# Graph-network kernel: attention scores from restacked fp16 parts of q and k, s2 spread by transposes, reordered queues

## The edit

The keys and queries are drained as fp16 high and low parts (ScalarE writes the high part, VectorE the low) instead of fp32 by one engine each. SyncE spills both to a scratch in HBM and reads them back restacked: for each head, 96 rows hold (q_high, q_high, q_low) against (k_high, k_low, k_high). A unit's scores are then four fp16 matmuls of 96 rows x 128 columns in place of one fp32 product of 128 rows x 512 columns, and GpSimd's widening is gone. The scales of the q and k weights are chosen so that the product is the true score. In layer 2, s2 is spread by transposing a stride-0 broadcast column, in place of two fp16 products with an fp16 diagonal that VectorE built; GpSimd scales s1 and s2 and negates the maxima. The order of steps changes on every engine.

```diff
@@ -57,12 +57,22 @@
 H_SCALE, W_NORM = 64.0, 2048.0
-T_SCALE = V_SCALE = H_SCALE
-S2_SCALE = 16.0
+T_SCALE = H_SCALE
+V_SCALE = 1.0
+NORM_SCALES = (H_SCALE ** -2, 1.0, H_SCALE ** -2, 1.0)
 SCALED = ("A0", "w0v", "w1q", "w1k", "w1v", "w1o", "w2", "wa")
 SQUARES_MIN, SQUARES_MAX = 1e-36, 1e36
+QK_SQUARES_MIN, QK_SQUARES_MAX = 1e-16, 1e16
+K_PART, Q_PART = 0.5, 2 * HD ** -0.5
 PASSES = ((0, 0), (0, 1), (1, 0))
+Q_PARTS = (0, 0, 1)
+K_PARTS = (0, 1, 0)
+STACK = len(Q_PARTS) * HD
...
@@ -197,10 +204,9 @@
         normsq = sb("normsq", [P, GB])
         rnorm = sb("rnorm", [P, GB])
         v0 = sb("v0", [P, GB, D])
-        qT = [sb(f"qT{p}", [P, C, COLS]) for p in range(2)]
-        kT = sb("kT", [P, C, COLS])
-        k_wide = [sb(f"k_wide{p}", [P, C, GB, HQ, N]) for p in range(2)]
+        q, k = (sb(n, [P, C, 2, COLS], F16) for n in "qk")
+        q_spill, k_spill = ([nc.dram_tensor(f"{n}_spill{p}", [C, P, 2, COLS], F16).ap() for p in range(2)] for n in "qk")
+        q_stack, k_stack = ([sb(f"{n}_stack{p}", [STACK, C * HQ, COLS], F16) for p in range(2)] for n in "qk")
...
@@ -210,8 +216,7 @@
         probsT = sb("probsT", [P, 2, HQ, N])
         attT1 = pair("attT1", [P, C, COLS])
         hp = sb("hp", [P, GB, D + 2])
-        s2_cols = pair("s2_cols", [P, GB])
-        s2_eye = pair("s2_eye", [P, GB, N])
+        s_true = sb("s_true", [P, GB, 2])
         e_sum = sb("e_sum", [P, GB, N])
...
@@ -337,30 +348,69 @@
         @block.sync
         def _(sp):
-            def load(g):
+            @for_group
+            def load(g, _):
                 if counts(R0.drained.at(g.ahead(-2), 10)):
                     sp.wait_ge(R0.drained.sem, R0.drained.at(g.ahead(-2), 10))
                 sp.dma_start(x0[g.parity][:], x_groups[g.index()]).then_inc(x0_loaded[g.parity], 16)
-            def store(g):
+            @for_group
+            def store(g, _):
                 sp.wait_ge(x4_ready.sem, x4_ready.at(g, GB))
                 sp.dma_start(out_groups[g.index()], x3[g.parity][:]).then_inc(stored[g.parity], 16)
-            load(Group(0))
+            def spill(g, m, parts, spills, spilled, stacked, drained):
+                sp.wait_ge(R1[m].drained.sem, R1[m].drained.at(g, drained))
+                if counts(g.ahead(-1).times(16 * len(Q_PARTS))):
+                    sp.wait_ge(stacked[m], g.ahead(-1).times(16 * len(Q_PARTS)))
+                sp.dma_start(spills[g.parity][m], parts[:, m]).then_inc(spilled[m], 16)
+            def stack(g, m, spills, pieces, stacks, spilled, stacked):
+                sp.wait_ge(spilled[m], g.times(16, 16))
+                for r, part in enumerate(pieces):
+                    sp.dma_start(stacks[g.parity][r * HD:(r + 1) * HD, m * HQ:(m + 1) * HQ, :],
+                                 spills[g.parity][m].rearrange("(h d) i n -> i d h n", h=HQ)[part])\
+                        .then_inc(stacked[m], 16)
+            @for_group
+            def spill_keys(g, m):
+                spill(g, m, k, k_spill, k_spilled, k_stacked, 2)
+            @for_group
+            def spill_queries(g, m):
+                spill(g, m, q, q_spill, q_spilled, q_stacked, 3)
+            @for_group
+            def stack_keys(g, m):
+                stack(g, m, k_spill, K_PARTS, k_stack, k_spilled, k_stacked)
+            @for_group
+            def stack_queries(g, m):
+                stack(g, m, q_spill, Q_PARTS, q_stack, q_spilled, q_stacked)
+            load(Group(0), 0)
             for dst, src in FIRST_WEIGHTS:
                 sp.dma_start(dst, src).then_inc(first_weights_loaded, 16)
             for dst, src in WEIGHTS:
                 sp.dma_start(dst, src).then_inc(weights_loaded, 16)
             def iteration(i):
-                g = i.ahead(1)
-                if g.exists():
-                    load(g)
-                g = i.ahead(-LAST)
-                if g.exists():
-                    store(g)
+                g0, g1, g2, g3, g4, g5 = (i.ahead(-lag) for lag in range(LAST + 1))
+                stack_queries(g2, 0)
+                spill_keys(g2, 1)
+                store(g5, 0)
+                stack_keys(g2, 1)
+                spill_queries(g2, 1)
+                load(i.ahead(1), 0)
+                stack_queries(g2, 1)
+                spill_keys(g1, 0)
+                spill_queries(g1, 0)
+                stack_keys(g1, 0)
             iterations(iteration)
             for p in range(2):
...
@@ -485,10 +537,12 @@
             def scores(g, u):
                 m, b = divmod(u, GB)
                 fill(S, g, u)
-                pe.wait_ge(k_wide_ready.sem, k_wide_ready.at(g, m + 1))
-                pe.wait_ge(R1[m].drained.sem, R1[m].drained.at(g, 3))
-                last = mm(S.tensor[:], qT[g.parity][:, m, b * N:(b + 1) * N],
-                          k_wide[g.parity][:, m, b, :, :].rearrange("p h n -> p (h n)"), start=True, stop=True)
+                if b == 0:
+                    pe.wait_ge(k_stacked[m], g.times(16 * len(K_PARTS), 16 * len(K_PARTS)))
+                    pe.wait_ge(q_stacked[m], g.times(16 * len(Q_PARTS), 16 * len(Q_PARTS)))
+                for h in range(HQ):
+                    last = mm(S.tensor[:, h * N:(h + 1) * N], q_stack[g.parity][:, m * HQ + h, b * N:(b + 1) * N],
+                              k_stack[g.parity][:, m * HQ + h, b * N:(b + 1) * N], start=True, stop=True)
                 last.then_inc(S.filled.sem, 1)
             @for_group
@@ -527,10 +581,9 @@
                     turn(R2, g, step, xhat2, step)
                 elif step == 6:
                     fill(R2, g, 6)
-                    pe.wait_ge(s2_ready.sem, s2_ready.at(g, 3))
-                    for part in range(2):
-                        last = mm(R2.tensor[:], ones_half[:], s2_eye[part][:].rearrange("p b n -> p (b n)"),
-                                  start=(part == 0), stop=(part == 1))
+                    pe.wait_ge(s_ready.sem, s_ready.at(g, 1))
+                    for b in range(GB):
+                        last = transpose(R2.tensor[:, b * N:(b + 1) * N], s_true[:, b, 1:2].to_broadcast([P, N]), ident[:])
                     last.then_inc(R2.filled.sem, 1)
                 elif step < 6:
                     b = step - 2
@@ -560,46 +613,45 @@
             def iteration(i):
                 g0, g1, g2, g3, g4, g5 = (i.ahead(-lag) for lag in range(LAST + 1))
-                layer0(g1, 1)
-                layer2(g5, 6)
-                turn_probs(g4, 7)
+                values(g3, 0)
+                layer0(g1, 2)
                 values(g3, 1)
-                layer0(g1, 2)
+                weigh_values(g4, 6)
                 weigh_values(g4, 7)
                 turn1(g2, 0)
                 scores(g3, 3)
+                turn1(g2, 1)
+                layer0(g1, 3)
+                project_out(g4, 0)
+                layer2(g5, 7)
                 turn_probs(g3, 0)
-                layer0(g1, 3)
-                turn1(g2, 1)
-                project_out(g4, 0)
+                scores(g3, 4)
+                layer2(g5, 8)
+                keys(g2, 0)
+                layer0(g1, 4)
+                layer2(g5, 9)
+                project_out(g4, 1)
+                keys(g2, 1)
+                queries(g2, 0)
+                turn_probs(g3, 1)
+                layer0(g1, 5)
                 weigh_values(g3, 0)
-                scores(g3, 4)
-                layer2(g5, 7)
-                layer0(g1, 4)
-                turn_probs(g3, 1)
-                layer2(g5, 8)
-                project_out(g4, 1)
-                keys(g2, 0)
-                layer2(g5, 9)
-                weigh_values(g3, 1)
-                layer0(g1, 5)
                 scores(g3, 5)
-                queries(g2, 0)
                 turn_probs(g3, 2)
                 layer0(g1, 6)
+                layer3(g5, 0)
                 scores(g3, 6)
-                keys(g2, 1)
-                layer3(g5, 0)
+                weigh_values(g3, 1)
                 turn_probs(g3, 3)
+                layer3(g5, 1)
+                weigh_values(g3, 2)
                 scores(g3, 7)
-                layer3(g5, 1)
                 layer0(g1, 7)
-                weigh_values(g3, 2)
                 layer2(g4, 0)
                 queries(g2, 1)
                 turn_probs(g3, 4)
@@ -608,22 +660,23 @@
                 weigh_values(g3, 3)
                 scores(g2, 0)
+                turn_probs(g3, 5)
                 layer2(g4, 2)
-                turn_probs(g3, 5)
                 layer0(g1, 9)
                 layer2(g4, 3)
                 scores(g2, 1)
                 weigh_values(g3, 4)
+                turn_probs(g3, 6)
                 layer2(g4, 4)
-                turn_probs(g3, 6)
                 layer0(g0, 0)
                 layer2(g4, 5)
                 weigh_values(g3, 5)
-                values(g2, 0)
                 scores(g2, 2)
-                weigh_values(g3, 6)
+                layer0(g0, 1)
+                layer2(g4, 6)
+                turn_probs(g3, 7)
...
@@ -672,9 +725,20 @@
```

(160 more changed lines are left out.)

80 lines of the change are left out of this document (45 added, 35 removed).

## The program it belongs to

```python
def layer1(x, adj, Wq, bq, Wk, bk, Wv, bv, Wo, bo):          # H, HD = 8, 32
    q = (x @ Wq + bq).reshape(b, n, H, HD)
    k = (x @ Wk + bk).reshape(b, n, H, HD)
    v = (x @ Wv + bv).reshape(b, n, H, HD)
    scores = einsum('bqhd,bkhd->bhqk', q, k) / sqrt(HD)
    scores = scores + (1.0 - adj)[None, None, :, :] * -1e9
    attn = softmax(scores, axis=-1)
    return einsum('bhqk,bkhd->bqhd', attn, v).reshape(b, n, d) @ Wo + bo

def layer2(x, W, a, beta, mask):
    h = x @ W
    s1, s2 = h @ a[:F, 0], h @ a[F:, 0]
    e = leaky_relu(s1[:, :, None] + s2[:, None, :], 0.2) * mask
    att = softmax(e, axis=2)
    return elu(att @ h + beta * h)
```

## The kernel as it stood

| | before |
|---|---|
| measured time, median of 3 | 1551.16 us |
| the profiled execution's own time | 1547.9 us |
| its span on the core | 1545.9 us |
| PE busy (TensorE matmuls) | 1442.2 us, 93% |
| DVE busy (VectorE) | 1287.4 us, 83% |
| ACT busy (ScalarE) | 1036.6 us, 67% |
| POOL busy (GpSimd) | 1078.9 us, 70% |
| queue 1 (all loads and stores) | 36.12 MB, 7.4% of 16 engines' span |
| chain that ended last | PE 77%, DVE 10%, issue 6%, ACT 4%, POOL 2% |

### Profiler output for the unedited kernel

The page is one execution under the profiler, slowest core; times in us unless marked ns, Lnnn a source line. Parts: engine busy times, 40 slices in busy tenths (PEclk is TensorE's granted clock), DMA queues, the critical chain, the costliest instruction groups (busy, mean ns, idle before and its releaser), DMA issues.

```text
span 1545.9 us, 33368 instructions
## 1 busy us (share of the span) xinstructions
PE 1442.2 (93%) x10451; PEld 942.0 (61%) x10451; DVE 1287.4 (83%) x5036; ACT 1036.6 (67%) x3417; POOL 1078.9 (70%) x1548
## 2 busy tenths in 40 slices
PE   4699999999999999999999999999999999998753
PEld 2466666666666666666666666666666666664421
DVE  3477999988899899888989998889999988888742
ACT  3166777777777777776777777777777678776532
POOL 1377777788777777787777777877777778866510
PEclk9999999999999999999999999999999999999865
DMA  3000000000000000000000100000000000000000
GB/s 93 14 16 27 2 29 28 29 29 28 29 27 3 28 29 29 29 28 29 29 2 28 29 29 29 28 29 29 3 27 29 28 28 29 15 15 15 15 14 14
DMA packets 37726, 38.24 MB, mean 25 GB/s; under 512 B 2352, under 2 KB 37424, under 8 KB 37552
## 3 DMA queue, kind: packets, MB, share of 16 engines
q1 hardware_dynamic: 37552, 36.12, 7.4%
HBM read 19.34 MB, written 16.78 MB: 23 GB/s over the span
## 4 chain that ended last, share of the span: by engine, by line
PE 77%; DVE 10%; issue 6%; ACT 4%; POOL 2%; SPq 1%; DMA 0%; POOLq 0%; DVEq 0%; ACTq 0%
PE R L414 31%; PE S L490 13%; PE PT L499 5%; PE R L407 5%; PE O L414 5%; PE PV L512 5%; PE R L557 4%; DVE e_masked L992 3%; PE R L456 3%; PE R L550 3%; ACT e_sum L710 3%; DVE e_leaky L985 2%; PE R L451 2%; DVE t_low L878 1%; DVE negmax L996 1%
## 5 line engine op out<-in xcount | busy, mean ns | idle before, releaser
L688 ACT ACTIVATE probs<-scores,negmax 128x128 f32<-128x128 f32 x1024 | 395.7, 392 | 2.8 <-DVE negmax L941 2.8
L941 DVE CUSTOM_DVE_ANT_0 scores<-S,mask 128x128 f32<-128x128 f32 x1024 | 235.4, 286 | 69.1 <-PE S L490 66.6
L1262 POOL TENSOR_TENSOR probs<-probs,rsums 128x512 f32<-128x512 f32 x256 | 265.0, 1041 | 38.4 <-DVE rsums L951 38.4
L490 PE MATMUL S<-k_wide,qT 128*128 128x512 f32 x512 | 270.7, 611 | 3.2 <-DVE negmax L941 3.2
L1255 POOL TENSOR_SCALAR k_wide<-kT,head_rows 128x512 f32<-128x512 f32 x256 | 210.5, 838 | 63.3 <-DVE kT L925 63.3
L1192 POOL TENSOR_SCALAR xhat<-x,negmean,rstd 128x256 f32<-128x256 f32 x384 | 227.0, 603 | 10.9
L688 ACT ACTIVATION_READ_ACCUMULATOR probs<-scores,negmax 128x1 f32 x1024 | 197.0, 192 | 0.0
L852 DVE BATCH_NORM_STATS2 stats<-x 128x6 f32<-128x256 f32 x512 | 185.9, 416 | 9.3 <-DMA x<-in_x 4.8
L643 ACT ACTIVATE hT_high<-R 128x512 f16<-128x512 f32 x192 | 114.3, 595 | 102.4 <-PE R L407 101.2
L846 DVE SCALAR_TENSOR_TENSOR hT_low<-R,hT_high 128x512 f16<-128x512 f32 x192 | 130.8, 681 | 49.3 <-ACT hT_high L643 45.0
L499 PEld LDWEIGHTS PT<-ident,probs 128*128 128x128 f32 x1024 | 124.2, 142 | 54.4 <-issue 34.2
(11 more groups left out here) (174 smaller groups left out, 4000.0 us busy)
## 6 DMA issues: line engine op xcount, KB each, us to landing
x<-in_x SPq DMA_DIRECT2D x32, 512.0 KB, 4.0
out<-x SPq DMA_DIRECT2D x32, 512.0 KB, 4.0
k_wide<-in_L_gnn_Wq SPq DMA_DIRECT2D x2, 256.0 KB, 4.5
k_wide<-in_L_gnn_Wk SPq DMA_DIRECT2D x2, 256.0 KB, 4.7
k_wide<-in_L_gnn_Wv SPq DMA_DIRECT2D x2, 256.0 KB, 5.0
k_wide<-in_L_gnn_Wo SPq DMA_DIRECT2D x1, 256.0 KB, 5.6
k_wide<-in_L_gnn_W SPq DMA_DIRECT2D x1, 256.0 KB, 3.7
k_wide<-in_L_gnn_a SPq DMA_DIRECT2D x1, 256.0 KB, 4.5
```

The costliest lines, as they stand in the source:

```text
L490: last = mm(S.tensor[:], qT[g.parity][:, m, b * N:(b + 1) * N], k_wide[g.parity][:, m, b, :, :].rearrange("p h n -> p (h n)"), start=True, ...
L688: last = activation(probs[:, u % 4, h, :], scores1[:, u % 2, h, :], ACT.Exp, scale=-1.0, bias=negmax[:, u, h:h + 1], accum_out=sums[:, u, ...
L941: last = v.tensor_tensor_reduce(scores1[:, u % 2, h, :], S.tensor[:, h * N:(h + 1) * N], mask1[:], -1.0, BIG, ALU.add, ALU.min, negmax[:, ...
L1262: p.tensor_tensor(probs[:, u % 4, :, :], probs[:, u % 4, :, :], rsums[:, u, :].unsqueeze(2).to_broadcast([P, HQ, N]), ALU.mult)\
```

## Measured

Change in run time: -9.6%.

The changed kernel takes 1400.65 us (median of four runs, 1398.74 to 1403.69) against 1550.71 us of the kernel before beside it (1548.96 to 1551.77): a ratio of 0.9037, 95% interval 0.9023 to 0.9052, 150 us less. The page of the profiled execution (its own time is 1401.42 us) follows.

A forecast was written before the change was run, and what follows sets the result against it. TensorE was taken to bound the steady part, then come out nearly level with VectorE at 40.5 us a group: (44.1 - 40.5) x 32 = 115 us off, less some 5, about 1440; predicted 1438 us, range 1398 to 1480.

The forecast's parts named there:

- TensorE bounds the steady part: Steady part of the kernel before: TensorE is the limit, busy 596.80 of 600 us; a group takes 44.1 us.
- The saving per group, 4.8 us: Scores on TensorE: 0.85 us per fp32 product becomes 0.25 for four fp16 matmuls, 8 x 0.60 off each group.
- Spreading s2 over the columns: Layer 2 on TensorE: same cost either side, two products of 0.21 us or four transposes at 0.11 us.
- VectorE comes out level with TensorE: Per group, VectorE needs 39.5 us or somewhat less, TensorE 39.3; neither full, so a group takes 40.5 us.
- ScalarE gains a microsecond and stays below 80%: ScalarE's load per group rises by about a microsecond, and the engine stays below 80% busy.
- The sum: 3.6 us a group x 32, less 5: Whole kernel: (44.1 - 40.5) x 32 = 115 us off, less some 5 us, leaves about 1440 us.
- The 5 us for a longer setup: Start of the kernel: longer setup and ramp take back some 5 us of the gain.
- The restacking through HBM lies off the path: Scratch traffic: about 2.6 MB a group, some 8 us of 16 engines in 40, early enough to delay nothing.
- The rival, scores that stall 5 us in each group behind one queue: SyncE's queue delivers restacked tiles late: a group takes 45.5 us, the kernel about 1595; slower was given 0.06.
- GpSimd "loses 6.6 us": GpSimd's load falls 6.6 us a group; no effect on the time was stated.

The follow-up runs named there:

- cheap scores alone, in the old arrangement: Kernel before with q and widened keys stored as single fp16 values, without low parts, each unit's scores one fp16 product of 512 columns: 1487.44 us, ratio 0.9618.

## Review

### Why the prediction was right, and where it was short

The forecast was 1438 us, between 1398 and 1480. The measured 1400.65 us lies inside by 2.65 us: the mechanism was right, and the size of the gain, 113 us forecast and 150 measured, came out a third larger.

The main cause: TensorE is the engine that limits the kernel, and the change takes work off it. The scores of a unit (one graph, four heads) took TensorE 0.86 us as one fp32 product and take 0.23 us as four fp16 matmuls of 96 rows, eight times in each group of four graphs. That is 5.0 us of a group of 44.1, and the group now takes 39.1. With the time put back on TensorE by two products of constants, and all else of the change kept, the kernel took 1556.06 us beside 1548.55 of the kernel before: nothing else in the change makes it faster while TensorE has as much to do as before. The cheap scores alone, in the old arrangement, gave 61 us (1487.44); the other 87 of about 148 come only with both, the cheap scores and the rest.

- **TensorE bounds the steady part: right.** It was busy for 99.5% of it before and is busy for 99.6% after. **The saving per group, 4.8 us: right**, measured 5.0. The Trainium skill, page "FP8 and Floating Point Precision", section "TensorE Precision Notes", has true fp32 as four passes through the array; the trace agrees, with 0.86 us for 512 fp32 columns and 0.21 us for 512 fp16 columns. Spreading s2 over the columns costs TensorE nearly the same on both sides, also as said: two products, 0.43 us from the first start to the next group's, before, and four transposes, 0.46 us, after.
- **VectorE comes out level with TensorE at 39.5 us a group, so neither will be full and a group takes 40.5 us: this step failed.** VectorE needs 36.3 us, and a group takes 39.1. The largest piece missed stood in the diff: two of its four drains (copies out of PSUM) of transposed probabilities per group go to ScalarE, 1.35 us. The operations on s2's columns and on the maxima, which the prediction named without a number, were 0.9 us, and two kinds of layer-2 operations, `e_leaky` and four `e_masked`, take 0.8 us less (991 to 688 ns and 485 to 364 ns), since in the new order no long GpSimd operation stands beside them (in one group of the kernel before, the widening ran from 731.8 to 735.3 us, and `e_leaky` started at 732.0). Taking the widening away is not enough for that: in the old orders without it `e_leaky` still took 1014 ns, beside other GpSimd operations. The low parts cost 0.735 instead of 0.68 us. The conclusion from "level" failed too: with work that nobody waits for added, VectorE ran at 95.6% beside a TensorE at 99.2%, and the kernel took 1411.99 us, 11 more. Two engines near to full did not slow each other much here. What slows more is a result that comes late in an engine's order: with the two drains put back on VectorE at ill-chosen places the kernel took 1435.37 us, and 0.87 us of its group of 40.4 is TensorE standing for one drain. That this is nearly the time forecast is chance: VectorE was no busier in it (92.7%) than in the changed kernel (92.8%).
- **ScalarE gains a microsecond and stays below 80%: half right.** It went from 32.0 to 33.0 us a group, but that is 84% of 39.1 us, and of the forecast's own 40.5 us it would have been 82%. It did no harm: TensorE's idle time of every kind is 0.17 us a group. The microsecond holds two terms that the forecast did not have, the two drains that moved here (2 x 0.59 us) and shorter operations (0.9 us less), which nearly cancel.
- **The sum: 3.6 us a group x 32, less 5.** Measured are 5.0 us a group in the steady part. Over all groups, with those of the fill and the drain, it is 4.7 us x 31 = 147; the 3 us to the measured 150 are within the spread of the runs. The 5 us for a longer setup did not come: the step of layer 2 that is easy to find, `e_leaky`, starts 0.8 us later for the first group.
- **The restacking through HBM lies off the path: right.** Queue 1 moves 120.04 MB instead of 36.12, 2.62 MB more a group as estimated, and 28.3% of 1399.6 us less 7.4% of 1545.9 us is 8.8 us of 16 engines in each group, against 8 forecast. The rival, scores that stall 5 us in each group behind one queue, did not come: TensorE waited 0.5 us in 1000 for a restacked tile:

```profile
PE S L544 <- DMA q_stack<-q_spill: 0.5, 2, 0.3
```

- **GpSimd "loses 6.6 us", with no price put on it: this term was missing.** Measured it loses 5.7 us a group, 33.8 to 28.2. With 5.5 us a group put back as work on constants the changed kernel took 1504.88 us (in two blocks) or 1474.98 us (spread over eight places), 104 or 74 us more, though GpSimd is busy for under 80% of the steady part in both. And the cheap scores alone, in the old arrangement with the widening, gave 61 us, since TensorE then stood 2.5 us in each group for results of VectorE and ScalarE (`t_low`, `att2b`, `h` and others). To bring TensorE's 5 us home, the other engines' results had to come as much earlier too; the freed GpSimd, the lighter VectorE and the new orders together do that. How the 87 us divide among the three is open, since each part taken alone made new collisions (cheap scores in the old orders without the widening took 1552.85 us, 65 us more than with it).

### What to carry to other kernels

Cutting the busiest engine's work sets the size of a gain; how much of it is kept depends on whether each result that this engine waits for comes as much earlier. Before trusting the cut, list the waits that end just in time in the old profile, and look at the queue that makes them. An engine at 75% is not free if its operations stretch those of a fuller one beside them, or stand in one queue ahead of a result that the busiest engine waits for.

### What the runs showed of the hardware that was not expected

- A VectorE operation on SBUF tensors can be stretched through more than one GpSimd operation. With the cheap scores in the old orders, the widening left out and the diagonal of s2 cut down, a 128x512 operation of VectorE on one SBUF tensor read twice (`e_leaky`) took 3.97 us instead of 0.69 in nearly every group: it started at 731.03 under a GpSimd operation that ended at 731.15 and was done at 735.00, after GpSimd's next two, which ended at 732.13 and 734.45. With the widening alone left out, a 128x128 one (`e_masked`), started just after a GpSimd sum of 2.39 us, took 2.42 us instead of 0.29. The Trainium skill, page "SBUF — State Buffer", section "SBUF: two separate sides", has the port pair shared by VectorE and GpSimd as an exclusive lock: between a VectorE operation with two SBUF inputs and a GpSimd operation that reads SBUF, the one that starts first has it for its whole instruction. The times of `e_masked` agree; `e_leaky` goes further, since VectorE seems to have lost the next two turns as well.
- In the run with the widening alone left out, a wait of 2.90 us of TensorE in each group was followed by 3.4 us at the granted clock 0.5 (the lower level, 1.2 GHz), with products of 512 columns 0.42 us apart instead of 0.21. With two drains moved to ScalarE in the old orders TensorE waited 2.7 us a group, and the clock fell to 0.5 there too, for 6.8 us from 702.0 on, while TensorE was waiting (700.0 to 702.7), for 3.4 us a group later, and after the same wait in the group after that (785 to 800 us) not at all. Waits of at most 1.2 us (GpSimd work spread) and 1.6 us (in blocks) left the clock at 1.00 in the whole window.
- ScalarE is faster without per-partition operands: the drain of q, which lost its scale column, went from 768 to 680 ns, the exponential of layer 2 from 486 to 390, the sum s1 + s2 (`e_sum`) from 462 to 367. The drain of q also went from fp32 to fp16 output, but that is not it: in the changed kernel drains of the same shape without such operands take 588 ns into fp32 and 591 into fp16. The Trainium skill, page "ScalarE: Activation LUTs", section "What ACT_TABLE_LOAD costs", gives about 93 ns for each such pointer operand; the traces agree with 88 to 96 ns.
